# A selective-scan layer loop on five engines: the same operations of each unit, issued in another order

### What is the reference?

```python
def mamba_layer(x, p):                      # x: (16, 324, 192); 16 such layers
    h = rmsnorm(x, nw)
    u, z = split(einsum('blh,ch->blc', h, in_w), 2)      # 384 channels each
    u = silu(causal_conv(u, cw, cb))                     # 4 taps, per channel
    proj = einsum('bli,ci->blc', u, xp_w)                # 48 dt, 16 B, 16 C rows
    dt_r, Bm, Cm = proj[..., :48], proj[..., 48:64], proj[..., 64:]
    dt = softplus(einsum('blr,ir->bli', dt_r, dtw) + dtb)
    A = -exp(a_log)
    # for each of 16 states n and each channel, over the 324 tokens in turn:
    #   h = exp(dt * A) * h + (dt * u) * B ;  y = sum over n of h * C
    y = selective_scan(u, dt, A, Bm, Cm, Dp)
    y = y * silu(z)
    return x + einsum('bli,hi->blh', y, ow)
```

### What was edited?

Every operation stays as it is; the lists of all five engines get another order. On TensorE the last sum is that of steps 14 and 15, and it stands ahead of the second z matmul; the first u matmul of a unit moves from the end of a step of the loop to the start of the next; the second broadcast of C moves from behind the first sum to the end of the step before. ScalarE computes decays, and VectorE scans, in a swapped order within most pairs; VectorE runs scan 5 in place of scan 4 in the earlier loop step. The deepest look-ahead (`DEEP`) goes from 5 units to 4. TensorE waits once for the bank ahead of the loop. The order of the loads and stores that SyncE issues (`sync_step`) changes too; that part of the diff is left out here.

```diff
@@ -330,14 +330,14 @@
 FREED = 2
 

-DEEP = 5
-
EXPS = (0, 1, 2, 3, 4, 5, 6, 7, 8, 9, 10, 11, 12, 13, 14, 15)
-SCANS = (0, 1, 2, 3, 4, 5, 6, 7, 8, 9, 10, 11, 12, 13, 14, 15)
+DEEP = 4
+
EXPS = (1, 0, 2, 3, 5, 4, 7, 6, 9, 8, 11, 10, 13, 12, 15, 14)
+SCANS = (0, 1, 2, 3, 5, 4, 7, 6, 9, 8, 11, 10, 13, 12, 15, 14)
 INPUTS = (0, 2, 4, 6, 8, 10, 12, 14)
 PRODUCTS = (0, 4, 6, 8, 10, 12, 14)
 POOL_PRODUCTS = (2, 10)
-SUMS = (0, 2, 4, 6, 8, 10, 14, 12)
+SUMS = (0, 2, 6, 4, 8, 10, 12, 14)
 
ALONE = ()
 SUMMED = 2
@@ -629,8 +629,10 @@
 
        def bank_before(u):
 
-            if runs(u - 1, 3):
-                return s_ur, 2 * (u + 2) + 1
+            if runs(u - 1, 0):
+                return s_oev, 2 * (u + -1) + 2
+            if runs(u - 1, 2):
+                return s_zev, 2 * (u + 1) + 2
             if runs(u - 1, 4):
                 return s_lnss, u + 4
             return None
@@ -644,9 +646,10 @@
 
            v, q, on = pass_of(u, par)
             freed = bank_before(u)
+            if on[2]:
+                freed = te_u(pe, v[2], q[2], 0, freed)
             if on[0]:
                 te_sum(pe, v[0], 0)
-                te_bcast(pe, v[0], q[0], 1)
             if on[2]:
                 freed = te_u(pe, v[2], q[2], 1, freed)
             if on[0]:
@@ -659,8 +662,8 @@
                 freed = te_conv(pe, v[2], 1, freed)
             if on[0]:
                 te_skip(pe, v[0], q[0])
+                te_sum(pe, v[0], 6)
                 te_sum(pe, v[0], 4)
-                te_sum(pe, v[0], 6)
             if on[2]:
                 freed = te_xp(pe, v[2], q[2], freed)
             if on[0]:
@@ -669,27 +672,27 @@
                 freed = te_dt(pe, v[2], 0, freed)
             if on[0]:
                 te_sum(pe, v[0], 8)
+            if on[2]:
+                freed = te_dt(pe, v[2], 1, freed)
+            if on[0]:
+                te_sum(pe, v[0], 10)
             if on[4]:
                 freed = te_ss(pe, v[4], freed)
-            if on[2]:
-                freed = te_dt(pe, v[2], 1, freed)
-            if on[0]:
-                te_sum(pe, v[0], 10)
+            if on[0]:
+                te_sum(pe, v[0], 12)
             if on[2]:
                 freed = te_z(pe, v[2], q[2], 0, freed)
             if on[0]:
                 te_sum(pe, v[0], 14)
             if on[2]:
                 freed = te_z(pe, v[2], q[2], 1, freed)
-            if on[0]:
-                te_sum(pe, v[0], 12)
-                freed = te_out(pe, v[0], 0, freed)
             if on[1]:
                 te_bcast(pe, v[1], q[1], 0)
             if on[0]:
+                freed = te_out(pe, v[0], 0, freed)
                 freed = te_out(pe, v[0], 1, freed)
-            if on[3]:
-                freed = te_u(pe, v[3], q[3], 0, freed)
+            if on[1]:
+                te_bcast(pe, v[1], q[1], 1)
 

@@ -833,13 +836,15 @@
         def scalar_step(act, u, par):
 
            v, q, on = pass_of(u, par)
-            if on[3]:
-                se_weighted_x(act, v[3], q[3])
+            if on[4]:
+                se_sq(act, v[4])
+            if on[0]:
+                se_decay(act, v[0], 7)
             if on[2]:
                 se_ur(act, v[2], 0)
             if on[0]:
-                se_decay(act, v[0], 7)
-                se_decay(act, v[0], 8)
+                se_decay(act, v[0], 6)
+                se_decay(act, v[0], 9)
             if on[3]:
                 se_rstd(act, v[3])
             if on[2]:
@@ -849,71 +854,69 @@
                 se_silu_z(act, v[1], q[1])
             act.preload_act_table_set(MAIN_SET)
             if on[0]:
-                se_decay(act, v[0], 9)
+                se_decay(act, v[0], 8)
             if on[2]:
                 se_conv(act, v[2], 0)
             if on[0]:
+                se_decay(act, v[0], 11)
                 se_decay(act, v[0], 10)
-                se_decay(act, v[0], 11)
             if on[2]:
                 se_conv(act, v[2], 1)
             if on[0]:
-                se_decay(act, v[0], 12)
+                se_decay(act, v[0], 13)
             act.preload_act_table_set(SILU_SET)
             if on[2]:
                 se_silu_u(act, v[2], q[2])
             act.preload_act_table_set(MAIN_SET)
             if on[0]:
-                se_decay(act, v[0], 13)
+                se_decay(act, v[0], 12)
             if on[2]:
                 se_xp(act, v[2])
             if on[0]:
+                se_decay(act, v[0], 15)
+            if on[2]:
+                se_dt(act, v[2], 0)
+            if on[0]:
                 se_decay(act, v[0], 14)
             if on[2]:
-                se_dt(act, v[2], 0)
-            if on[0]:
-                se_decay(act, v[0], 15)
+                se_c_rows(act, v[2], q[2])
             if on[1]:
                 se_copy_A(act, v[1])
-            if on[4]:
-                se_log_ss(act, v[4])
+            if on[2]:
+                se_dt(act, v[2], 1)
+            if on[1]:
+                se_decay(act, v[1], 1)
+            if on[2]:
+                se_exp_x(act, v[2])
             if on[1]:
                 se_decay(act, v[1], 0)
             if on[4]:
-                se_copy_nw(act, v[4])
-            if on[2]:
-                se_dt(act, v[2], 1)
-            if on[1]:
-                se_decay(act, v[1], 1)
-            if on[2]:
-                se_exp_x(act, v[2])
+                se_log_ss(act, v[4])
+            if on[2]:
+                se_log(act, v[2])
                 se_one_plus(act, v[2])
-                se_log(act, v[2])
+                se_less(act, v[2])
                 se_z(act, v[2], 0)
-                se_less(act, v[2])
             if on[1]:
                 se_decay(act, v[1], 2)
+                se_decay(act, v[1], 3)
             if on[2]:
                 se_z(act, v[2], 1)
+            if on[4]:
+                se_copy_nw(act, v[4])
             if on[3]:
                 se_copy_cb(act, v[3])
-            if on[1]:
-                se_decay(act, v[1], 3)
-            if on[5]:
-                se_sq(act, v[5])
-            if on[1]:
-                se_decay(act, v[1], 4)
+            if on[2]:
+                se_lost(act, v[2])
+            if on[4]:
+                se_weighted_x(act, v[4], q[4])
             if on[0]:
                 se_out(act, v[0], 0)
-            if on[2]:
-                se_c_rows(act, v[2], q[2])
-                se_lost(act, v[2])
             if on[1]:
                 se_decay(act, v[1], 5)
+                se_decay(act, v[1], 4)
             if on[0]:
                 se_out(act, v[0], 1)
-            if on[1]:
-                se_decay(act, v[1], 6)
 

@@ -955,21 +958,21 @@
 
            v, q, on = pass_of(u, par)
             if on[0]:
-                ve_scan(dve, v[0], 5)
+                ve_scan(dve, v[0], 4)
+                ve_scan(dve, v[0], 7)
                 ve_scan(dve, v[0], 6)
-                ve_scan(dve, v[0], 7)
                 ve_product(dve, v[0], 4)
                 ve_product(dve, v[0], 6)
+                ve_scan(dve, v[0], 9)
                 ve_scan(dve, v[0], 8)
-                ve_scan(dve, v[0], 9)
+                ve_scan(dve, v[0], 11)
                 ve_scan(dve, v[0], 10)
-                ve_scan(dve, v[0], 11)
                 ve_product(dve, v[0], 8)
                 ve_product(dve, v[0], 10)
+                ve_scan(dve, v[0], 13)
                 ve_scan(dve, v[0], 12)
-                ve_scan(dve, v[0], 13)
+                ve_scan(dve, v[0], 15)
                 ve_scan(dve, v[0], 14)
-                ve_scan(dve, v[0], 15)
                 ve_product(dve, v[0], 12)
                 ve_product(dve, v[0], 14)
             if on[1]:
@@ -980,8 +983,8 @@
             if on[1]:
                 ve_scan(dve, v[1], 2)
                 ve_scan(dve, v[1], 3)
-                ve_scan(dve, v[1], 4)
                 ve_product(dve, v[1], 0)
+                ve_scan(dve, v[1], 5)
 

@@ -1025,11 +1028,10 @@
         def gpsimd_step(pool, u, par):
 
            v, q, on = pass_of(u, par)
-            if on[0]:
-                ge_product(pool, v[0], 2)
             if on[1]:
                 ge_add(pool, v[1], 2)
             if on[0]:
+                ge_product(pool, v[0], 2)
                 ge_dbu(pool, v[0], 8)
                 ge_dbu(pool, v[0], 10)
             if on[1]:
@@ -1037,10 +1039,9 @@
             if on[0]:
                 ge_dbu(pool, v[0], 12)
                 ge_dbu(pool, v[0], 14)
+                ge_product(pool, v[0], 10)
             if on[3]:
                 ge_x_norm(pool, v[3], q[3])
-            if on[0]:
-                ge_product(pool, v[0], 10)
             if on[1]:
                 ge_dbu(pool, v[1], 0)
                 ge_dbu(pool, v[1], 2)
@@ -1206,11 +1207,14 @@
             for u in range(-DEEP, 0):
                 step(eng, u, u % 2)
 
-        def all_units(step, eng):
-            early(step, eng)
+        def looped(step, eng):
             with eng.Fori(0, UNITS // 2) as two:
                 for par in range(2):
```

(86 more changed lines are left out.)

### What did one profiled run look like?

One profiled execution on the slowest core, in us unless ns is written; L12 is line 12 of the kernel. 1 busy time (PEld: TensorE's weight loads), 2 busy tenths in 40 slices (PEclk: granted clock), 3 DMA queues, 4 the chain that ended last, 5 costly groups with the idle time before them and its releaser, 6 DMA issues. The chain is left out here.

```text
span 14503.8 us, 195321 instructions
## 1 busy us (share of the span) xinstructions
PE 12326.5 (85%) x51460; PEld 6438.0 (44%) x51460; DVE 12770.4 (88%) x7215; ACT 11732.1 (81%) x22046; POOL 12506.1 (86%) x4049
## 2 busy tenths in 40 slices
PE   7888888888888888888888888888888888888889
PEld 4444444444444444444444444444444444444767
DVE  2999999999999999999999999999999999998633
ACT  4888888888888888888888888888888888887211
POOL 2999999999999999999999999999999999997033
PEclk8999999999999999999999999999999999999799
DMA  3454554545455554545454554545454554544022
GB/s 102 147 151 148 150 153 150 153 147 153 145 158 154 150 149 145 153 145 151 147 157 149 151 149 146 152 146 152 148 154 148 152 153 148 151 145 145 25 66 54
DMA packets 790335, 2046.42 MB, mean 141 GB/s; under 512 B 97316, under 2 KB 345828, under 8 KB 790112
## 3 DMA queue, kind: packets, MB, share of 16 engines
q1 hardware_dynamic: 658208, 1643.86, 32.9%
q0 software_dynamic: 131280, 400.72, 14.8%
q10 hardware_dynamic: 720, 0.55, 0.0%
HBM read 1373.63 MB, written 286.41 MB: 114 GB/s over the span
## 5 line engine op out<-in xcount | busy, mean ns | idle before, releaser
L997 POOL TENSOR_TENSOR dbu<-dtu_rep,b_rep 128x1944 f32<-128x1944 f32 x2052 | 9086.2, 4511 | 652.9 <-DVE h L924 306.8
L924 DVE TENSOR_TENSOR_SCAN h<-ps,dbu 128x972 f32<-128x972 f32 x4101 | 8683.4, 2162 | 335.5 <-ACT ps L703 294.0
L703 ACT ACTIVATE ps<-dt_rep,A_cur 128x323 f32<-128x323 f32 x12309 | 5887.1, 521 | 1186.5 <-DVE h L924 1136.5
L932 DVE TENSOR_TENSOR h<-h,ps 128x1944 f32<-128x1944 f32 (+1 forms) x1793 | 3463.5, 1966 | 0.0
L528 PE MATMUL ps<-h,fold 128*32 128x486 f32 x16384 | 3377.5, 590 | 98.6 <-DVE h L932 98.6
L598 PE MATMUL ps<-u_raw,w_cv 128*128 128x162 f32 (+7 forms) x8256 | 1829.0, 375 | 191.0 <-ACT u_pre L746 189.6
L1006 POOL TENSOR_TENSOR h<-h,c_rep 128x1944 f32<-128x1944 f32 (+1 forms) x512 | 1918.2, 3746 | 0.7 <-DMA c_rep<-b_rows 0.7
L598 PEld LDWEIGHTS ps<-u_raw,w_cv 128*128 128x128 f32 x8256 | 1338.8, 190 | 826.3 <-ACT u_pre L746 322.1
L528 PEld LDWEIGHTS ps<-h,fold 128*32 128x32 f32 x16384 | 715.9, 111 | 1808.4 <-issue 1665.9
L585 PE MATMUL ps<-x_norm,w_u 96*128 96x324 f32 (+1 forms) x4136 | 995.2, 384 | 257.5 <-ACT x_T L733 251.1
L560 PE MATMUL ps<-x_norm,w_z 96*128 96x324 f32 (+1 forms) x4128 | 991.8, 384 | 109.6 <-ACT z_pre L727 94.0
(11 more groups left out here) (182 smaller groups left out, 13276.1 us busy)
## 6 DMA issues: line engine op xcount, KB each, us to landing
dtu_rep<-dtu_rows SPq DMA_DIRECT2D x1028, 486.0 KB, 6.1
dt_rep<-dt_rows SPq DMA_DIRECT2D x1028, 486.0 KB, 6.3
b_rep<-b_rows SPq DMA_DIRECT2D x1028, 162.0 KB, 5.8
dt<-exp_x POOLq DMA_DIRECT2D x258, 486.0 KB, 4.5
dt<-dtu POOLq DMA_DIRECT2D x258, 486.0 KB, 4.5
dt<-u_pre POOLq DMA_DIRECT2D x257, 486.0 KB, 4.4
dtu_rows<-dtu SPq DMA_DIRECT2D x257, 486.0 KB, 3.0
dt_rows<-dt SPq DMA_DIRECT2D x257, 486.0 KB, 3.8
```

What stands on the lines that cost most here:

```text
L703: ins = act.activation(decay[s % 2][:, it * L + 1:(it + 1) * L], dt_rep[:, s % NR, it, 1:L], ACT.Exp, scale=A_cur[:, it * N + s:it * N + s ...
L924: dve.tensor_tensor_scan(flat(h, s), decay[s % 2], flat(dbu, s), 0.0, ALU.mult, ALU.add).then_inc(s_scan, 1)
L932: dve.tensor_tensor(steps(h, s, n)[:, mine, :], steps(h, s, n)[:, mine, :], each(c_ps, n)[:, mine, :], ALU.mult).then_inc(s_prod, 1)
L997: pool.tensor_tensor(steps(dbu, s, 2), steps(dtu_rep, r, 2), each(b_rep[:, q, :], 2), ALU.mult).then_inc(s_dbu, 1)
```

### How fast was the old version?

| measured | value |
|---|---|
| median of 3 runs | 14500.78 us (14489.78 to 14502.89) |
| profiled execution: own time, span | 14505.63 us, 14503.8 us |
| VectorE (DVE) busy | 12770.4 us (88%) |
| GpSimd (POOL) busy | 12506.1 us (86%) |
| TensorE (PE) busy | 12326.5 us (85%) |
| ScalarE (ACT) busy | 11732.1 us (81%) |

### What was predicted before the run?

VectorE, the busiest engine, was taken to set the pace; a unit of 51.3 - 2.25 + 0.2 = 49.3 us saves 256 x 2.0 = 510 us, less some 40 for collisions, giving 14,030 us, range 13,880 to 14,330.

### What happened to the run time?

The edit saved 2.2% of the run time.

The changed kernel took 14,167.47 us (median of 4 runs, 14,164.08 to 14,188.33) against 14,500.87 us for the kernel before (median of 4): 0.9775 of the time before, with a 95% interval of 0.9758 to 0.9792. It is 333 us faster; the prediction said 470.

The account below looks back on a forecast made before the run.

Parts of the forecast that it names:

- the main cause: VectorE ahead of the gate: with TensorE's last sum ahead of the second z matmul, the 2.25 us wait a unit should go.
- The count behind it: New lists worked through by trace durations: last sum about 8.0 us after scan 14, VectorE busy for about 8.5 us.
- the wait lay on the path: The gate's wait of 2.25 us a unit lies on the path: VectorE sets the pace, GpSimd waits for its scans.
- About 1 us of idle time in a unit, against 0.8 us before: VectorE's swapped scans need decays that depend on scans just ended; this idle time adds 0.2 us a unit.
- the 510 us of the sum: Saving over the whole loop: 256 units times 2.0 us, from a unit of 51.3 - 2.25 + 0.2 = 49.3 us.
- the 40 us taken off for collisions: Taken from the 510 us saving over 256 units, for collisions that a hand count misses.
- GpSimd fits in 49.5 us a unit: GpSimd's 48.0 us of work a unit, like TensorE's bank chain, was said to fit in 49.5 us, but closely.
- The length of the unit before, 51.3 us: Loop unit of the kernel before, taken as 4000 us / 78 waiting gates; starting point of the sum.
- The forecast slower side: TensorE's bank chain outgrows 51.3 us; scans wait: 52.3 us a unit, about 14,760 us; chance 0.08 slower by over 0.2%.

### Why was the prediction right in direction and in the main cause, and too large?

**The main cause.** The kernel got faster because the last of the eight sums stands ahead of the second z matmul on TensorE, so that VectorE no longer sits idle ahead of the gate. That wait was 518.3 / 236 = 2.2 us a unit before and is 2.6 us in all over 241 units after (1,000 to 13,000 us in either kernel). Two runs show it: with only this place undone in the changed kernel the time was 14,706.26 us, slower than before, and with only this place changed in the kernel before it was 14,110.24 us, against 14,500.87 before and 14,167.47 for the whole change. The count behind it held too: in the unit around 7,045 us of the changed kernel the sum ends 7.6 us after scan 14 (7046.44 - 7038.83), while VectorE has work for 8.3 us (to 7047.16); the prediction had counted 8.0 and 8.5.

**That the wait lay on the path** was right as well: VectorE had 47.8 us of work (11,264.96 us of 12,000) in a unit of 50.97 us, 2.2 us of waiting for the gate and 0.84 us of other waits, and GpSimd waited for its scans.

**"About 1 us of idle time in a unit, against 0.8 us before" is the step that failed.** This was the allowance for what comes back once the gate's wait is gone, and it was put down to decays. VectorE's two largest waits other than the gate's, and GpSimd's for its reloads, from 1,000 to 13,000 us, before and then after:

```profile
DVE h L924 <- ACT ps L703: 177.6, 198, 1.4
DVE h L924 <- POOL dbu L997: 12.0, 8, 2.3
```

```profile
POOL dbu L1000 <- DMA dtu_rep<-dtu_rows: 346.0, 241, 2.4
POOL dbu L1000 <- DMA b_rep<-b_rows: 72.5, 70, 4.0
...
DVE h L927 <- POOL dbu L1000: 205.7, 250, 3.9
DVE h L927 <- ACT ps L706: 193.8, 297, 2.0
```

With the small rest, VectorE's waits other than the gate's were 0.84 us a unit before and 1.69 us after, so 0.85 us came back where 0.2 was put. Nearly all of it is the wait for GpSimd's inputs, 0.05 us a unit before and 0.85 us after; that for decays went from 0.75 to 0.80 us only. The missing 0.65 us is 166 us over 256 units, most of what lies between the 510 us of the sum and the 333 measured; the 40 us taken off for collisions fell short of it.

**That GpSimd fits in 49.5 us a unit, "but closely", was where it went wrong.** The count took GpSimd's 48.0 us of work and left out its wait for the reload of dtu_rep, the rows of dt*u that DMA spreads over the partitions for its inputs; in the kernel before that wait was 81.1 us over 78 units, about 1 us each. That is no slack that a faster VectorE uses up, as GpSimd frees the rows itself and then waits for their reload. After the change 47.8 us of work (11,548.18 us of 12,000) and (346.0 + 72.5) / 241 = 1.7 us of waits for reloads, of dtu_rep and of b_rep (the same for B), make 49.5 us, which is the unit of 49.69 us but for 0.2. In the list of SyncE, which issues the loads in order, other loads stand ahead of and between the two reloads that are needed first; loads stood between them in the kernel before too. With those two moved ahead, nothing else changed, the changed kernel took 13,894.19 us; with half of one GpSimd product left out instead it took 13,862.84 us. So GpSimd's cycle was on the path. How much of the 273 us from moving the two reloads came straight from its shorter wait is open, as about half goes with fewer units in which TensorE ran at its lower clock.

**The length of the unit before, 51.3 us, was 0.3 us too high.** It came from dividing 4,000 us by the 78 gates with a wait, 51.3 us; the first and last gate of a longer stretch give 50.97. A whole count in a short stretch is good to one part in 78, 0.65 us, and with 256 units that is 170 us. Here it did no harm, as the saving was worked out from the differences alone.

**The forecast slower side**, a bank chain longer than 51.3 us because of the first u matmul and the copies behind decays, did not come: the unit was 49.69 us. But the rest of the new order earned nothing as a whole: the swap of the last sum and the z matmul alone took 14,110.24 us, 57 us less than the whole change. The whole change with the two reloads moved ahead took 13,894.19 us, 216 us less than the swap alone, so the order of the loads may have hidden what the other lists had to give; the swap alone with its reloads moved was not tried, and that is open.

### What carries over to other kernels?

When the wait of the leading engine goes, add up the next engine's cycle from starts and with its waits for its own reloads, not from its busy time: a buffer that an engine frees and then waits to have filled again is part of its cycle. In a queue that issues in order, put the reload that is needed first ahead of those needed later. And try the one move that removes the wait by itself before a new order of everything.

### What did the hardware show that was not expected?

GpSimd's rows overlap, so its durations cannot be added. In the changed kernel two inputs in a row show as 9.05 us and the dtu product ahead of them as 2.74:

```profile
7020.68 2.74 POOL L1026 TENSOR_TENSOR dtu<-dt,u_act 128x972 f32<-128x972 f32 x1
7022.89 9.05 POOL L1000 TENSOR_TENSOR dbu<-dtu_rep,b_rep 128x1944 f32<-128x1944 f32 x2
```

From start to start the dtu product takes 2.21 us, and the two inputs 7031.41 - 7022.89 = 8.52 us, or 4.26 each. The mean of the page rose from 4,511 to 4,657 ns, but in the kernel before the start-to-start time is 4.27 us too (two inputs from 7032.35 to 7040.88, the next dtu product). Over either whole trace, where a row overlaps the next, the median from the start of an input to the next start is 4.28 us, so GpSimd did not get slower. The Trainium skill, GPSIMD Engine Reference, section 2.1 Instruction dispatch, says that each of its cores begins the next instruction when it has done its own share of the last; the overlap of about 0.5 us in these rows agrees with that.

TensorE's granted clock fell in 151 of 246 units of the changed kernel. In one unit of the changed kernel, the windows around such a fall show (busy us and number of instructions of TensorE's matmuls, its weight loads, VectorE, ScalarE and GpSimd, then granted clock, DMA share and GB/s):

```profile
7027.00:7029.00 2.00, 1.06 (x3) 0.80 (x4) 2.00 (x3) 1.98 (x3) 2.00 (x2) 0.90 0.25 87
7029.00:7035.00 6.00, 6.00 (x14) 2.58 (x14) 5.50 (x3) 4.04 (x9) 6.00 (x3) 0.50 0.95 298
7035.00:7041.00 6.00, 5.67 (x26) 1.82 (x24) 4.62 (x4) 5.67 (x13) 5.59 (x2) 0.96 1.03 411
```

It came after 2.23 us in which TensorE waited for ScalarE's u_act (first row below). The four dt matmuls at the lower level, 1.2 GHz, took 1.99 us, and the four of the other half, pieces of the same sizes in another order, at 2.4 GHz 1.09 us:

```profile
7027.94 2.98 PE L617 MATMUL ps<-u_act,w_x 128*128 128x324 f32 x6 [2.23 <-ACT u_act L757]
...
7032.23 1.99 PE L624 MATMUL ps<-xp_rows,w_dt 128*128 128x324 f32 x4
...
7036.52 1.09 PE L624 MATMUL ps<-xp_rows,w_dt 128*128 128x162 f32 x4
```

In this unit ScalarE, at 7034.25, had waited 1.35 us for the slow four before it could read their result, a decay came behind that, and VectorE's scan at 7036.65 had waited 1.38 us for it. Before the change units with such a fall had a GpSimd cycle 1.9 us longer than the others, in the changed kernel 0.5 us, and 1.5 us with the reloads of dtu_rep moved ahead.
